# A graph network on one core: 24 of 49 blocks by dense products in passes 2 and 3 instead of 22, and 8 in pass 1 instead of 6

### Which function is being tuned?

```python
edge_index = jnp.stack([src, dst])
x = _layernorm(x + _L0_gnn_ref(x, edge_index, weight, attn_l, attn_r))   # softmax over four heads, two rows of x per node
x = _layernorm(x + _L1_gnn_ref(x, W, edge_index))                        # pass 1: h = x @ W; out = segment_sum(h[src] * norm, dst)
x = _layernorm(x + _L2_gnn_ref(x, edge_index, edge_weight, W1, b1, W2, b2))
#     passes 2 and 3: twice relu(segment_sum(dinv[row] * w * dinv[col] * (x @ W)[row], col) + b), w with a second loop of weight 1
x = _layernorm(x + _L3_gnn_ref(x, W, edge_index))                        # the last stage: summed the other way, into src
```

### Which lines change?

Two more blocks are dense in each of the three passes: `ND` goes from 22 to 24, and `D1` from 6 to 8 blocks, three apart instead of four. With it, `AHEAD[3]` (products of pass 3 made behind pass 2) goes from 26 to 24, and two buffer sizes follow the new layout.

```diff
-ND = {2: 22, 3: 22}
+ND = {2: 24, 3: 24}
 NB0 = {p: NBK - n for p, n in ND.items()}
 DN0 = {2: 0, 3: ND[2] * 7, 4: (ND[2] + ND[3]) * 7}
 NDW = max(ND.values())
 NBW = NBK - NDW
-D1 = [1, 5, 9, 13, 17, 21]
+D1 = [1, 4, 7, 10, 13, 16, 19, 22]
 GB1 = [b for b in range(NBK) if b not in D1]
...
-AHEAD, LEAD, SLACK = {2: 6, 3: 26}, {2: 42, 3: 49}, {2: 10, 3: 24}
+AHEAD, LEAD, SLACK = {2: 6, 3: 24}, {2: 42, 3: 49}, {2: 10, 3: 24}
...
-KEYS_AT = 11
+KEYS_AT = 9
...
             sb(f"{name}_kept", [P, NBW, NC], dtype)
             Mr.extend([sb(f"Mr{len(Mr) + i}", [P, P], F32R) for i in range(3)])
-            sb(f"{name}_rest", [P, 16])
+            sb(f"{name}_rest", [P, 48])
```

### What does the profiler show before the change?

The page is one execution under the profiler, slowest core; times in us unless marked ns, Lnnn a source line. Parts: engine busy times, 40 slices in busy tenths (PEclk is TensorE's granted clock), DMA queues, the critical chain, the costliest instruction groups (busy, mean ns, idle before and its releaser), DMA issues.

```text
span 3210.1 us, 58440 instructions
## 1 busy us (share of the span) xinstructions
PE 3033.4 (94%) x18853; PEld 2504.6 (78%) x18853; DVE 2385.7 (74%) x8623; ACT 1776.6 (55%) x4661; POOL 2273.7 (71%) x2215
## 2 busy tenths in 40 slices
PE   6888999998999999799999999999999999999998
PEld 5766878777868777578888888888888887777786
DVE  6868888888888888558777777566666765777776
ACT  3657767767767777534444444344444444455544
POOL 6737777777777777567777777577777774677774
PEclk9989999999999999899999999999999999999999
DMA  6347767767777777767777676677777777666664
GB/s 203 112 150 213 233 208 229 237 205 223 228 214 234 227 220 243 247 205 216 217 215 214 211 216 210 200 217 223 228 226 223 226 222 253 221 219 220 203 226 141
DMA packets 328178, 688.50 MB, mean 214 GB/s; under 512 B 64023, under 2 KB 168925, under 8 KB 326971
## 3 DMA queue, kind: packets, MB, share of 16 engines
q1 hardware_dynamic: 215102, 392.17, 36.9%
q0 software_dynamic: 103952, 284.41, 30.6%
q10 hardware_dynamic: 8812, 8.11, 0.8%
HBM read 506.51 MB, written 177.95 MB: 213 GB/s over the span
## 4 chain that ended last, share of the span: by engine, by line
PE 71%; DVE 12%; DMA 10%; ACT 4%; issue 2%; POOL 2%; SPq 0%; ACTq 0%; DVEq 0%
PE PS L2606 25%; PE PS L2654 8%; PE PS L2711 7%; DMA Gs<-T,idx 6%; PE PS L2656 6%; PE PS L2556 4%; PE PS L2584 4%; PE PS L2391 3%; PE PS L2392 2%; PE PS L2527 2%; DMA G<-T,idx 2%; PE PS L2696 2%; POOL Gs L2785 1%; PE PS L2513 1%; DVE soh L1882 1%
## 5 line engine op out<-in xcount | busy, mean ns | idle before, releaser
L2785 POOL DMA_INDIRECT Gs<-T,idx x1746 | 1821.3, 1043 | 648.3 <-issue 224.8
L2606 PE MATMUL PS<-H,aw 128*128 128x256 f32 x4312 | 1094.3, 381 | 6.6 <-DMA aw<-AW 6.1
L2606 PEld LDWEIGHTS PS<-H,aw 128*128 128x128 f32 x4312 | 806.8, 190 | 121.8 <-issue 6.8
L2179 ACT ACTIVATE R<-Gs,wD 128x256 fp32r<-128x256 f32 x972 | 488.3, 507 | 696.0 <-PE PS L2656 439.3
L1701 DVE SCALAR_TENSOR_TENSOR R<-Gs,wD,R 128x256 fp32r<-128x256 f32 x972 | 470.9, 484 | 373.8 <-ACT R L2179 368.8
L2656 PE MATMUL PS<-R,Mr 128*128 128x512 f32 x972 | 561.9, 580 | 7.5 <-DVE R L1701 7.3
L2654 PE MATMUL PS<-Gs,M 128*128 128x257 f32 x1548 | 499.6, 407 | 26.4 <-DMA Gs<-T,idx 24.9
L2799 POOL DMA_INDIRECT G<-T,idx x312 | 325.2, 1042 | 167.3 <-DVE Mr L2014 55.4
L2711 PE MATMUL PS<-HH,cr 128*128 128x512 f32 x1617 | 429.5, 393 | 3.4 <-DVE cr L1971 3.0
L2711 PEld LDWEIGHTS PS<-HH,cr 128*128 128x128 f32 x1617 | 303.7, 188 | 70.5 <-DVE cr L1971 4.3
L2654 PEld LDWEIGHTS PS<-Gs,M 128*128 128x128 f32 x1548 | 264.9, 196 | 56.5 <-DMA Gs<-T,idx 25.8
(11 more groups left out here) (337 smaller groups left out, 4680.8 us busy)
## 6 DMA issues: line engine op xcount, KB each, us to landing
aw<-AW SPq DMA_DIRECT2D x308, 448.0 KB, 3.6
AW<-awp SPq DMA_DIRECT2D x264, 256.0 KB
AT<-atp SPq DMA_DIRECT2D x392, 128.0 KB
br<-AT SPq DMA_DIRECT2D x56, 896.0 KB, 5.2
Gs<-T,idx POOLq DMA_INDIRECT x1746
AT<-atf SPq DMA_DIRECT2D x49, 256.0 KB
T<-H SPq DMA_DIRECT2D x96, 128.0 KB
cr<-AT SPq DMA_DIRECT2D x7, 1024.0 KB, 5.4
```

Of the source, the lines that this page charges most:

```text
L2179: e.activation(R[at_][:, 0:D], G[slot][:, 0:D], ACT.Copy, scale=wD[:, k // NC, k % NC:k % NC + 1]).then_inc(s_rw, 1)
L2606: ins = e.matmul(ps, aw[n_ % NAW][:, s_ % 7, :], rows_in(p)[:, s_, :], start=s_ == 0, stop=s_ == NBK - 1)
L2785: e.indirect_dma_start(G[slot][:, 0:D], None, TAB[p][0:N, :], bass.IndirectOffsetOnAxis(ap=idx[:, block_of(p, k), k % NC:k % NC + 1], axis ...
```

### How fast was the old version?

| | |
|---|---|
| time, median of 3 runs (lowest to highest) | 3207.84 us (3200.86 to 3209.63) |
| the profiled execution: time, span | 3211.9 us, 3210.1 us |
| busy over the span | PE 94%, PEld 78%, DVE 74%, POOL 71%, ACT 55% |
| pass 1, 480 to 1120 us, busy | PE 603, DVE 537, POOL 481, ACT 470 of 640 us |
| the turn from pass 1 to pass 2, 1280 to 1360 us | PE 59 of 80 us; DMA share 0.85, then 0.73 |
| pass 2, 1640 to 2040 us, busy | PE 400, DVE 296, POOL 289, ACT 178 of 400 us |
| granted TensorE clock, mean | 0.982 |

### What happened to the run time?

Change in run time: +2.5%.

| | before | after |
|---|---|---|
| time, median of 8 runs (lowest to highest) | 3208.74 us (3200.86 to 3216.39) | 3288.41 us (3284.82 to 3296.17) |
| profiled execution: span | 3210.1 us | 3288.0 us |
| start to the last gathered product of pass 1 | 1360.8 us | 1368.7 us |
| from there to the last dense product of pass 3 | 1305.8 us | 1370.5 us |
| from there to the end | 543.5 us | 548.8 us |

The change made the kernel slower by 2.5%: ratio 1.0253, 95% interval 1.0237 to 1.0268, or +79.7 us. The prediction was 3322 us, at least 3290. In the profiled executions passes 2 and 3, with the turn into pass 2, account for 64.7 us of the 77.9 us, pass 1 for only 7.9 us, and what follows for 5.3 us.

What follows compares the result with a forecast made beforehand. The prediction took TensorE to bound all three passes. Its terms, 69 (passes 2 and 3) - 5 (their start) + 45 (pass 1) + 5 (turn to pass 2), gave +114 us, 3322 us, range 3290 to 3345.

Steps and rivals of the forecast that it cites:

- +69 us for four blocks: Passes 2 and 3: each swaps two gathered blocks (4.1 us of TensorE) for dense ones (21.4 us), +34.5 us per pass.
- the start of the passes: First hundred microseconds of a pass wait for gathers in part; a denser mix hides some, about -5 us.
- the turn to pass 2: Last dense block of pass 1 moves later, so H is refilled while TensorE already waits for gathers: some +5 us.
- +54 us of TensorE: Pass 1: dense products +42 us, 36 chunks fewer -12, weighing +14, merged positions and counts an estimated +10.
- about a fifth of pass 1's chain is not TensorE, and some work will fall into those waits: I take +45 us: Pass 1: of the +54 us of added work, some falls into waits that are not TensorE, leaving +45 us.
- the 36 chunks: Pass 1: 36 gathered chunks fewer save 12 us, at 0.334 us of TensorE each.
- The strongest way to the other side: Gathers set the pace: 36 chunks fewer save up to 49 us per pass; half realised, about 3140 us; faster 0.03.

### Why was the prediction right in passes 2 and 3 and wrong in pass 1?

The main cause of the measured loss of 79.7 us is that TensorE bounds passes 2 and 3 nearly alone, and each block that goes from gathered to dense takes more of it: 49 products of 0.436 us instead of 18 chunks of 0.230 us. These passes make 64.7 us of the loss. The prediction had that. It missed pass 1, where it added 45 us and the profiles have 7.9.

**Passes 2 and 3: right.** The prediction took these two prices from the chain of waits and came to +69 us for four blocks, less an estimated 5 us for the start of the passes, and put +5 us for the turn to pass 2 beside it. In the profiled executions the time from the last gathered product of pass 1 to the last dense product of pass 3, which holds all three terms, went from 1305.8 to 1370.5 us, +64.7 against +69. With these passes changed alone it was +68. As the sum by TensorE's prices alone comes out, the 72 chunks fewer brought nothing beyond their TensorE time; the chain after, from 1510 to 2070 us, is TensorE alone. No run tests the 5 us for the start. The stretch behind the last dense product of pass 3, which the prediction put at nothing, took 5.3 us more; it took 547 to 549 us in all four kernels with 24 dense blocks in passes 2 and 3 and 541 to 546 us in the five with 22. Why was not looked into.

**Pass 1: wrong, and this is the miss.** The prediction added up the products of the two more dense blocks, of the weighing and of the counts to +54 us of TensorE and took +45 of them as time. The work is as it said: with the records of pass 1 counted and multiplied by their widths at 2.4 GHz (an fp32 record twice its columns, by which a product of 256 columns in two records takes 0.427 us), TensorE's streaming time rose from 880 to 932 us. But pass 1 grew by 7.9 us only. The step that failed is "about a fifth of pass 1's chain is not TensorE, and some work will fall into those waits: I take +45 us": it let 9 us fall in, and it took the pass for bound by TensorE. Already its reading was low: over all its lines 30% of the chain from 480 to 1120 us is not TensorE. Two things stood in its place, both measured.

*TensorE alone paces pass 1 only in the bursts, the stretches over which the 49 products of one dense block are spread among the gathered chunks.* In them it is 98 to 99% busy. Between them it and VectorE are each about 90% busy and wait for each other, and a chunk takes 1.4 to 1.5 us in every kernel, of which its own product holds 0.33 us. With 108 dense products (46 us of TensorE) left out of the changed kernel, 26 us went away, 0.24 us each instead of 0.43: the bursts that were thinned from 0.97 to 0.28 products a chunk went from 1.61 to 1.41 us a chunk and no lower. With the products of each dense block packed into 34 chunks instead of 50, and no work added, the changed kernel took 23 us more (ratio 1.0325 to the kernel before in the same round, instead of 1.0253), and pass 1 24 us more. So the cost of a product depends on how many share a chunk: none at 0.6, about half a microsecond for each above 0.72. The change has 0.97 where the kernel before had 0.72, but its other half, the two more weighed blocks, evened the order of building so that it was not 1.4. That is why the whole change costs less than its halves: eight dense blocks in pass 1 alone, at 1.44 a chunk, cost 43.5 us, the 24 in passes 2 and 3 alone 52.8, and both together 79.7.

The Trainium skill says in "Perfetto Trace Analysis", section "Optimization Strategy": where a kernel has regimes with different most-contended engines, interleaving them may help. The trace agrees: bursts with TensorE at 98 to 99% alternate here with stretches in which VectorE, at 89 to 90%, is as busy as TensorE, and mixing them more evenly is worth 23 us of 3316.

*The end of pass 1 and the turn to pass 2: right in one half, and the other half missed.* The prediction had the refill of H (the table of pass 2, 6.4 MB into SBUF) move to the end of pass 1 and cost some 5 us in the turn. The turn did get longer: the first gathered product of pass 2 came 34.1 us after the last one of pass 1, not 28.2. It is not the refill by itself that does this, for with nothing but the refill held back it came after 29.3 us; with the last dense block's products stretched to the end of pass 1 as well it came after 35.8 us. And before, the refill had run under the last gathers, where 30% of the chain was waits for them. With nothing but the refill held back, the kernel before took 9.4 us less (3196.2 against 3205.6 us; ratio 0.9956 to 0.9985), and its last 71 chunks of pass 1 took 98.9 us instead of 109.3. The later refill gives back more than the turn costs.

The sum by these prices: 52 us of work at 0.24 / 0.43 is 29 us, less 9 is 20 us for pass 1. The profiles have 7.9. Of the 12 us between, some 7 are what two profiles of the same program differ by in pass 1; the rest is open. Where the 7.9 us lie can be counted out: the bursts take 54 us more above the pace of 1.43 us that a chunk has between bursts (404 chunks at 1.609 us instead of 407 at 1.475), the 36 chunks fewer take away 51 us at that pace, the tail gives back 10 us, and the other chunks, which now carry more weighing each, take 14 us more. The prediction gave the 36 chunks only their TensorE time, 12 us. This is a count and no experiment: no run took chunks away alone.

**The strongest way to the other side**, that gathers set the pace everywhere and fewer of them make the kernel faster, did not come. It is false for passes 2 and 3, where fewer gathers bought no time beyond TensorE's. For pass 1 it had a true part: outside the bursts a chunk takes 1.4 us and not TensorE's share of it, and at the end of the pass waits for gathers hold the largest share of the chain, at 1.56 us a chunk with the refill beside them and 1.41 without. (Its sum also comes to 3134 us and not to 3140.)

The range was drawn for the sum of the parts and left pass 1 no room to cost nearly nothing; the time fell 1.6 us below its lower end.

### What carries over to other kernels?

Price added work per stretch, not per pass. From 480 to 1120 us of pass 1 TensorE was 94% busy before, and yet in the stretches between bursts, over a third of the time, it held only 46% of the chain and VectorE 39%; cut the window at the places where the mix changes, and look at busy shares and chain on either side. The Trainium skill says in "Perfetto Trace Analysis", section "Identifying the Most-Contended Engine", that the busy share of matmuls is no good measure of how close TensorE is to its limit. The trace agrees: pass 1 before was recorded as 92% busy (1036 of 1120 us), but the widths of its products stream in 880 of 1121 us at 2.4 GHz, 78%. The reason given there, that pipelined instructions look smaller, is not what is seen here: the records make TensorE look busier than its streaming time.

In pass 1 here filler work was free up to 0.6 products a chunk and cost its full price above 0.72, so spread such work as evenly as dependences allow before counting the operations. And a bulk load placed "early, beside other transfers" can cost more than the wait it saves: here holding 6.4 MB back to the end of the pass gained 9.4 us.

### What did the runs show that was not expected?

- The two halves of a change were not additive, and not because they share an engine: one half set the schedule that made the other cheap (43.5 + 52.8 against 79.7 us).
- In the kernel before, TensorE's mean granted clock from 1280 to 1360 us was 0.83, that is part of the stretch at 1.2 GHz, while it was busy for 59 of 80 us; after, busy for 79 of 80, it was 1.00. In the kernel after the clock fell later, to 0.77 from 1368 to 1390 us, where TensorE was busy for 15 of 22 us and waited for the first weights and for rows of the new table on their way to HBM. How much time this alone is worth was not measured.
- With 24 dense blocks in passes 2 and 3 alone pass 1 ended 24 us earlier than before, though it had two more blocks to weigh. About 10 us of that is what the late refill gives in the tail, and some 7 us can be the spread between two profiles; the rest goes with the slower pace of the dense products, 0.58 a chunk instead of 0.72.
- The turn to pass 2 is 34 to 37 us long in the four kernels whose last dense product of pass 1 stands within 18 us of the pass's end, and 28 to 31 us in the five others, late refill or not.
